# Audio tower with a routed spline FFN: weight ring of 12 slots, twelve units moved behind the tables, 128-row token layout, other order on GpSimd and in the last tiles

## What was changed

- The ring has 12 slots instead of 8 and loads run 10 units ahead instead of 6. A step scales four units instead of five, 36 in all; units 36 to 43 are scaled and stored after the tables, units 44 to 47 after VectorE's work for tile 0.
- `xt`, the token layout that feeds the window norms, is stored with 128 rows (three of zeros) instead of 125. The input of group 1 is issued before the wait for the parameters, and the convolution of two images of group 0 stands ahead of the window sums on TensorE.
- On GpSimd the power of `rstd1` stands between the fourth and the fifth scatter.
- At the end TensorE does `hidden` of the last tile right after that of the last but one, and `last_layer` of tile NT-4 after both; ScalarE and VectorE are reordered in part.

```diff
-WPS = 5
-NWG = 48
-SLOTS = 8
-AHEAD = 6
+WPS = 4
+NWG = 36
+SLOTS = 12
+AHEAD = 10
...
-        xt = sb("xt", [L, B * C])
+        xt = sb("xt", [D, B * C])
...
             for part, (lo, hi) in enumerate(PARTS):
+                pe_conv(pe, 0, part)
                 pe.wait_ge(s["xsq_ready"], part + 1)
...
             sp.dma_start(wg[:], wgate).then_inc(n_ld, 16)
+            sp_group(sp, 1)
             held(sp)
...
             load_rows(2, 0)
+            for n in range(NWG, 44):
+                sp_unit(sp, n)
...
                     first_blocks(t)
+                if t == 1:
+                    for n in range(44, NWB):
+                        sp_unit(sp, n)
...
-            for t in range(NT - 2, NT):
-                last_layer(t - 3, (t - 3) % 2)
-                hidden(t, t % 2)
-            for t in range(NT - 3, NT):
+            last_layer(NT - 5, 1)
+            hidden(NT - 2, 0)
+            hidden(NT - 1, 1)
+            for t in range(NT - 4, NT):
                 last_layer(t, t % 2)
...
             tile_step(NT - 2, 0)
-            tile_step(NT - 1, 1)
+            half_of_h2(NT - 2, 0)
+            squares_mid(NT - 3)
+            start_mid(NT - 2, 0)
             half_of_h2(NT - 1, 1)
             squares_mid(NT - 2)
+            gated(NT - 4, 0)
             start_mid(NT - 1, 1)
...
                 pool_rstd2(pool, it - 2)
-                pool_rows(pool, it - 3, 0, GB * TOPK)
+                pool_rows(pool, it - 3, 0, GB)
                 pool_rstd1(pool, it)
+                pool_rows(pool, it - 3, GB, GB * TOPK)
...
                 dve_shift2(dve, it - 2)
-                for i in range(4):
-                    dve_weight(dve, it, i)
+                dve_weight(dve, it, 0)
+                dve_weight(dve, it, 1)
...
                 dve_hot(dve, it - 2)
+                if it > 0:
+                    dve_weight(dve, it, 2)
                 dve_stats1(dve, it)
                 dve_moments1(dve, it)
...
                 dve_hb(dve, it)
-                dve_weight(dve, it, 4)
+                if it == 0:
+                    dve_weight(dve, it, 2)
+                dve_weight(dve, it, 3)
...
+            for n in range(NWG, 44):
+                dve_unit(dve, n)
             cubes_in(0, 0)
...
-            for t in range(4):
+            tile_step(0, 0)
+            for n in range(44, NWB):
+                dve_unit(dve, n)
+            for t in range(1, 4):
                 tile_step(t, t % 2)
...
             cubes_mid(NT - 2)
-            silu_mid(NT - 1, 1)
             bases_mid(NT - 2)
             left_mid(NT - 2, 0)
+            silu_mid(NT - 1, 1)
             cut_mid(NT - 1)
```

More of the change, by code:

```diff
@@ L342, in unit, with dve_unit @@
             return w3, wst[n % SLOTS][:, BLK:RAW].unsqueeze(1).broadcast_to([D, NB, D])
[L344 to L348, removed]
+        def dve_unit(dve, n):
             dve.wait_ge(w_loaded[n % SLOTS], 16 * (n // SLOTS + 1))
@@ L352, in dve_weight @@
             nc.vector.tensor_tensor(to, w3, scaler, ALU.mult).then_inc(s["w_scaled_by_dve"], 1)
+        def dve_weight(dve, it, i):
+            if it * WPS + i < NWG:
+                dve_unit(dve, it * WPS + i)
         PARTS = ((0, EARLY), (EARLY, B))
@@ L361, in pe_setup @@
             for part, (lo, hi) in enumerate(PARTS):
+                pe_conv(pe, 0, part)
                 pe.wait_ge(s["xsq_ready"], part + 1)
-                pe.matmul(wsq_ps[part][:, lo:hi], const("band", L), xsq[:, lo:hi], start=True, stop=True
+                pe.matmul(wsq_ps[part][:, lo:hi], const("band", L), xsq[0:L, lo:hi], start=True, stop=True
                           ).then_inc(s["window_sums"], 1)
@@ L496, in act_squares @@
             for lo, hi in PARTS:
-                nc.scalar.activation(xt[:, lo * C:hi * C], xt[:, lo * C:hi * C], ACT.Square
+                nc.scalar.activation(xt[0:L, lo * C:hi * C], xt[0:L, lo * C:hi * C], ACT.Square
                                      ).then_inc(s["x_squared"], 1)
@@ L652, in dve_window_sums @@
                 dve.wait_ge(s["x_squared"], part + 1)
-                nc.vector.tensor_reduce(xsq[:, lo:hi], xt[:, lo * C:hi * C].rearrange("p (b c) -> p b c", c=C),
+                nc.vector.tensor_reduce(xsq[:, lo:hi], xt[0:L, lo * C:hi * C].rearrange("p (b c) -> p b c", c=C),
                                         AX.X, ALU.add).then_inc(s["xsq_ready"], 1)
@@ L942, in _ @@
             for it in range(NSTEP):
-                sp_group(sp, it + 1)
+                if it > 0:
+                    sp_group(sp, it + 1)
                 sp_h2(sp, it - 2)
@@ L1021, in _ @@
             for it in range(NSTEP):
-                pe_conv(pe, it, 0)
-                pe_conv(pe, it, 1)
+                if it > 0:
+                    pe_conv(pe, it, 0)
+                    pe_conv(pe, it, 1)
                 pe_conv(pe, it, 2)
@@ L1487 @@
     from concourse.bass_utils import run_bass_kernel_spmd
-    xtok = np.asarray(x).transpose(1, 0, 2).reshape(L, B * C)
+    xtok = np.zeros((D, B * C), np.asarray(x).dtype)
+    xtok[:L] = np.asarray(x).transpose(1, 0, 2).reshape(L, B * C)
     xt = np.asarray(x).transpose(2, 0, 1).reshape(C, B * L)
```

## The computation

```python
h = tok(x)                      # x: 32 x 125 x 64, conv of 9 taps to 128, window norm, tanh, relu
h = h + attn(layernorm(h))      # decayed linear attention: scores are weighted with 0.1 * 0.9^(t-1-s)
h = h + ffn(layernorm(h))       # 8 experts, top 2 by a softmax gate

def kan_linear(x, base_w, spline_w, scaler, grid):
    base = silu(x) @ base_w.T
    spline = einsum('nic,oic->no', b_splines(x, grid), spline_w * scaler[..., None])
    return base + spline
# expert: kan_linear(h1 * h2) with h1, h2 = kan_linear(x) 128 -> 256, the last one 256 -> 128
```

## Baseline

| what | value |
| --- | --- |
| median of 3 runs (lowest, highest) | 1027.43 us (1021.97, 1029.14) |
| profiled execution, its time | 1020.84 us |
| its span | 1018.8 us |
| TensorE, VectorE, ScalarE, GpSimd busy | 92%, 84%, 62%, 26% |
| last parameter load (`wg`) lands | 17.6 us |
| last scatter of the first stage issued | 183.0 us |
| first matmul of tile 0 | 195.8 us |
| DMA share of the 16 engines, 64 to 169 us | 1.01 to 1.04 |

### Its profile

How to read it: one execution, slowest core, us unless ns; L and a number is a source line. 1 busy time by engine, 2 the same in 40 slices (tenths; PEclk the granted TensorE clock), 3 DMA queues, 4 the chain that set the end, 5 groups by cost and what they waited for, 6 DMA issues and landing times.

```text
span 1018.8 us, 26634 instructions
## 1 busy us (share of the span) xinstructions
PE 934.3 (92%) x7954; PEld 910.3 (89%) x7954; DVE 857.1 (84%) x1821; ACT 627.4 (62%) x1467; POOL 265.3 (26%) x221
## 2 busy tenths in 40 slices
PE   1899883399999999999999999999999999999994
PEld 1677763399999999999999999999999999999994
DVE  2898887479888888888888888888888888888864
ACT  1343441486776667777777766677777777666741
POOL 2247777201121211222122112111112111122122
PEclk9997976599999999999999999999999999999997
DMA  6999999231000000100006686210000000000100
GB/s 194 347 386 383 371 374 338 64 96 38 11 11 10 10 11 10 13 13 10 10 10 196 188 253 193 57 12 10 13 11 10 10 10 10 10 10 10 11 6 8
DMA packets 57208, 95.33 MB, mean 94 GB/s; under 512 B 9245, under 2 KB 38909, under 8 KB 57053
## 3 DMA queue, kind: packets, MB, share of 16 engines
q1 hardware_dynamic: 42426, 86.54, 24.6%
q0 software_dynamic: 14752, 8.44, 6.2%
HBM read 267.38 MB, written 32.82 MB: 295 GB/s over the span
## 4 chain that ended last, share of the span: by engine, by line
PE 81%; DVE 7%; DMA 6%; POOL 3%; issue 2%; ACT 1%; SPq 0%; DVEq 0%; POOLq 0%
PE bank L1050 51%; PE bank L1062 26%; POOL routed L645 2%; DMA w_scaled<-wst 2%; DMA wst<-wraw 2%; DVE wst L352 1%; PE bank L380 1%; DMA wg<-wgate 1%; DMA routed<-rows,pos 1%; PE bank L1039 1%; DMA out<-ye,tag 0%; DVE st L715 0%; POOL rstd L617 0%; DVE feat_mid L1425 0%; PE bank L487 0%
## 5 line engine op out<-in xcount | busy, mean ns | idle before, releaser
L1050 PE MATMUL bank<-feat_in,wb 128*128 128x128 f32 x4752 | 543.2, 276 | 4.0 <-DVE feat_in L1385 4.0
L1050 PEld LDWEIGHTS bank<-feat_in,wb 128*128 128x128 f32 x4752 | 537.7, 193 | 4.3 <-DVE feat_in L1385 4.3
L1062 PE MATMUL bank<-wb,feat_mid 128*128 128x128 f32 x2376 | 278.8, 277 | 6.6 <-DVE feat_mid L1431 6.6
L1062 PEld LDWEIGHTS bank<-wb,feat_mid 128*128 128x128 f32 x2376 | 273.1, 194 | 7.0 <-DVE feat_mid L1431 7.0
L1232 POOL DMA_INDIRECT out<-ye,tag x66 | 124.6, 1888 | 479.9 <-ACT ye L1171 442.8
L1144 ACT ACTIVATE g<-bank 128x256 f32<-128x256 f32 x66 | 25.3, 383 | 232.7 <-PE bank L1050 232.7
L1425 DVE SCALAR_TENSOR_TENSOR feat_mid<-u_mid,p_mid 128x256 f32<-128x256 f32 x264 | 94.5, 421 | 2.3
L1112 ACT ACTIVATE dist_mid<-u_mid 128x256 f32<-128x256 f32 x264 | 87.5, 405 | 1.4 <-DVE u_mid L1393 1.4
L1240 POOL DMA_DIRECT2D tag<-routed x66 | 36.9, 559 | 187.9 <-DMA out<-ye,tag 176.8
L645 POOL DMA_INDIRECT routed<-rows,pos x64 | 79.4, 1241 | 23.4 <-issue 18.7
L1411 DVE TENSOR_TENSOR a_mid<-a_mid,m_mid 128x1024 f32<-128x1024 f32 x66 | 80.7, 1223 | 1.0 <-ACT a_mid L1162 1.0
(11 more groups left out here) (133 smaller groups left out, 944.0 us busy)
## 6 DMA issues: line engine op xcount, KB each, us to landing
wb<-w_scaled SPq DMA_DIRECT2D x390, 512.0 KB
wst<-wraw SPq DMA_DIRECT2D x48, 576.0 KB, 7.7
wb<-wbase SPq DMA_DIRECT2D x396, 64.0 KB
w_scaled<-wst SPq DMA_DIRECT2D x42, 512.0 KB, 9.6
xr<-routed SPq DMA_DIRECT2D x66, 64.0 KB, 1.9
xs<-x SPq DMA_DIRECT2D x8, 250.0 KB, 7.4
out<-h SPq DMA_DIRECT2D x8, 234.0 KB
tag<-routed POOLq DMA_DIRECT2D x66, 1.0 KB, 2.0
```

The source lines that it names most:

```text
L1050: mm = pe.matmul(hid_ps[p][k // 2][:, k % 2, :], wb[k][:, c, :], feat_in[p][:, c, :], start=(c == 0), stop=(c == KC - 1))
L1062: mm = pe.matmul(y_ps[p], feat_mid[p][:, c, f, :], wb[4 + f][:, c, :], start=(f == 0 and c == 0), stop=(f == 1 and c == KC - 1))
```

## Expected

The prediction took the loop over tiles as bound by TensorE and unchanged. Its terms, -4.7 - 2.5 - 3.5 + 4 + 2 + 3.7 = -1, gave about 1026 us; it predicted 1025 us, range 1013 to 1033.

## Measured

Change in run time: +2.1%.

The changed kernel takes 1045.88 us (median of 4 runs, 1041.55 to 1046.43) against 1024.72 us before: 1.0213 times as long, 95% interval 1.0189 to 1.0238. The profiled execution took 1046.43 us, its span is 1044.4 us.

What follows compares the result with a forecast made beforehand.

Steps and rivals of the forecast that it cites:

- the start: First stage up to its first steps: parameters spread evenly over DMA engines, minus 4.7 us; two images convolved early, minus 2.5.
- the loop over tiles keeps its length: Loop over tiles: bound by TensorE, so its length does not change.
- steps 0 to 2 each lose one unit: minus 3.5: First stage, steps 0 to 2: VectorE scales one weight unit less in each, minus 3.5 us in all.
- the new order on GpSimd closes a loop: Steps 3 to 7: shift2, variance, power, four scatters, power of rstd2; 18.0 us at most against 16.8 a step, plus 4.
- its way to end clearly faster: Steps 3 to 9: fall to about 15.3 us instead of 17.5, 11 us less, giving 1014 us.
- eight units behind the tables slow about four of the last scatters by 1 us each: End of the first stage: moved units on VectorE slow the last scatters on GpSimd, of which plus 2 us was kept.
- the entry into the loop: Between first stage and loop over tiles: could move the end; the other four units fit into VectorE's idle time.
- the tail: Last tiles: VectorE's silu of NT-2 stalls 8 us behind last_layer of NT-4, four come back, plus 3.7 us.

Runs made afterwards that it cites:

- the best kernel with the bunch: The changed kernel with GpSimd's old order, the old tail, and VectorE starting units 36 to 43 only after the last scatter landed: 1014.66 us, ratio 0.9920.

## Review

### Why the prediction was wrong

The forecast was 1025 us, no change; the kernel takes 2.1% longer. The main cause is the order on GpSimd: with the power of `rstd1` put between the fourth and fifth scatter, the next power of `rstd2` comes later and VectorE waits for it at the head of four of the steps 3 to 7 (10.7 us in all, none before). Undoing that alone brings the changed kernel from 1.0213 to 1.0051 of the time before (about 17 us), and making that edit alone in the kernel before makes it 1.14% longer (11.8 us). The second cause is the eight units scaled back to back beside the last scatters: one scatter takes 9.99 us instead of 0.97. With the eight scaled in only 8 of their 1024 columns that scatter takes 0.98 us and the kernel 1035.85 us, about 10 less. Against both stands the start, which gives back about 8 us.

- **Right: the loop over tiles keeps its length.** 750.4 us in both traces.
- **Right in size, wrong in its parts: the start.** Forecast: 4.7 us from the layout of 128 rows and 2.5 us from two early convolutions. Measured: parameters 7.7 us earlier, `hb` of step 0 8.2 us earlier, so at most about 0.5 us is left for the convolutions. The DMA engines had moved 163 GB/s in the first 10 us and now move 276 in the first 9.9, so time was lost from the start, and not only in the last 7 us, where the DMA share stood at 0.32 (10 to 12 us). That the layout is the cause is argued from this and not shown by a run of its own. The Trainium skill, "DMA: Bandwidth & Descriptors", section "Why a DMA increments its semaphore by 16 and not by 1", states that a DMA runs on the largest number of engines up to 16 that divides the slowest dimension of both its sides; worked out by that rule, an estimate, 125 rows use 5 engines and 128 rows 16. The trace agrees: 0.32 of 16 engines is 5.1. With only the new start and the deeper ring left of the change, the kernel takes 1014.24 us, 0.9918 of before.
- **Wrong: "steps 0 to 2 each lose one unit: minus 3.5".** Steps 1 and 2 grew by 3.2 us. Step 1 lost no unit: two of step 0 now stand behind its `hb`, so that VectorE scales five from there to the next `hb`, as before. It grew by 2.7 us, because TensorE ran at a granted clock of 0.50 from 30 to 34 us, after it had been busy for only 1.41 of the 4 us ahead of that, and one wait of VectorE for it lasted 1.5 us. Step 2 did scale four units instead of five, and took 15.5 us against 15.0, though TensorE's clock was 1.00: VectorE waited for ScalarE (0.85 us) and TensorE instead.
- **The step that failed: "the new order on GpSimd closes a loop ... 18.0 us at most ... plus 4 over five steps".** The loop was the right one, but a step took 18.6 us as a mean. Its half from the variance to `shift2` was forecast at 8.6 us at most and measured 7.5 to 8.5. Its other half, from `shift2` to the variance, was put at VectorE's own work, 9.4 us with three units; it took 10.0 in two steps and 11.6 to 12.2 in three (10.0 to 10.3 in all five with the old order back). In step 5, one of the three, TensorE had been idle at the head of the step (3.13 us, waiting for what follows from `shift2`) and was granted a clock of 0.57 and then 0.50. In the five steps VectorE waited 10.4 us for TensorE and ScalarE, with the old order 4.7. Together 93.1 us, plus 9.3. What is more, the comparison was with a step of 16.8 us, while the moved units shorten it to 15.5 without the new order: with the old order back the five steps take 77.5 us. The order thus cost 15.6 us in these steps and not 9.3. The prediction had named a step of about 15.3 us as its way to end clearly faster; that step is real, and the order itself took it away. (Its sum does not come out, though: seven steps from 17.5 to 15.3 us are 15 us less and not the 11 stated.) The loop also leaves scatters and a power of an older group behind step 7, another 4.4 us that the sum did not have.
- **The term that was mis-sized: "eight units behind the tables slow about four of the last scatters by 1 us each".** A single scatter took as long as all eight and itself, 9.0 us more than its usual 0.97, where the forecast was 2 for all. The estimate was taken from scatters beside the units of a step, 2.00 us each.
- **Left out: the entry into the loop.** The forecast put the stores and loads of twelve units at nothing. They now stand among those of the first tiles' rows and blocks: one transfer of rows, issued behind four stores of 512 KB, took 7.90 us where 1.8 is the median. From the first matmul to tile 3 it is plus 4.1.
- **Right: the tail.** Forecast was that VectorE's silu of tile NT-2 waits 8 us for `last_layer` of NT-4 and that 3.7 of them reach the end; it waited 8.41, and from `hidden` of NT-2 to the end it is plus 3.7 (44.0 against 40.3 us). With only the order of the last tiles put back it is 39.8 us.

The misses add up (measured less forecast): start -1, steps 1 and 2 +6.7 with all three units counted there, steps 3 to 7 +5.3, last scatters +11.3 (7.0 of the held one, 4.3 of the left-over group and rounding), entry +4.2, together 26.5 on a sum of -1, against 25.6 measured.

### What to carry to other kernels

When work is reordered on an engine that hands small results to another, follow the whole loop of handoffs into the next step before counting what becomes free: a power pulled ahead of four scatters put the next power behind them. Compare with the step as the rest of the change would make it, not with the step of before. Work taken out of a busy stage and placed in a bunch is priced by what it meets there, and a slowdown seen beside a few operations need not hold beside eight: 1 us became 9. Here the best kernel with the bunch (1014.66 us) and the one with all units spread over the steps (1014.24 us) cannot be told apart.

### What the runs showed of the hardware

- A row scatter on GpSimd (its row numbers lie in SBUF) that starts beside eight 128x1024 multiplies of VectorE in a row took 9.99 us in three kernels, about as long as all eight (9.15 us) and the scatter itself. Beside eight of 8 columns it took 0.98 us. Beside the one to four wide multiplies in a row of a step it took at most 2.01 us, about one multiply and itself. So it got in between there and not here; the runs do not show why. The Trainium skill, "SBUF — State Buffer", section "Who interferes with whom", states that VectorE and GpSimd share one pair of ports under an exclusive lock, and that an operation of VectorE with two SBUF inputs contends with one of GpSimd that reads SBUF. The Trainium skill, same page, section "SBUF: two separate sides", states that the one that starts first gets the pair for its whole instruction and the other blocks. The 2.0 us agree with that; the 9.99 us span eight instructions and are longer than that rule gives. A plain DMA that GpSimd issued beside the same eight multiplies took 0.61 us, as without them.
- The granted clock of TensorE in a stage of short, dependent work can differ between kernels with the same program there, and with it the time by 3 to 5 us: step 1 alone by 2.7, all up to the end of step 7 by 4.5. In the changed kernel TensorE was busy 1.41 of the 4 us from 26 to 30, at a clock of 0.72, and the next 4 us were granted 0.50, of full speed 2.4 GHz, that is 1.2 GHz; with only the order of the last tiles put back, the same work comes 0.5 us earlier, TensorE was busy as long there (1.42 us from 25.5 to 29.5), the clock stayed at 1.00, and step 1 took 12.8 instead of 15.4 us. With only GpSimd's old order put back it fell to 0.50 as well. One of the four runs of the changed kernel was 4 us below the others, which would fit, but it has no trace of its own. Whether it is chance or something of the kernel stays open, and with it up to 4 or 5 us of the difference of any two of these kernels.

The stretches from 26 and from 30 us in the changed kernel (the third figure from the end is TensorE's clock):

```profile
26.00:30.00 4.00, 1.41 (x8) 1.25 (x7) 3.15 (x5) 1.82 (x5) 0.82 (x1) 0.72 1.08 376
30.00:34.00 4.00, 4.00 (x13) 2.63 (x12) 3.31 (x6) 1.53 (x5) 0.00 (x0) 0.50 0.99 370
```

The same stretch from 30 us with only the order of the last tiles put back:

```profile
30.00:34.00 4.00, 3.75 (x22) 2.59 (x20) 3.90 (x9) 2.33 (x6) 0.00 (x0) 1.00 1.02 408
```
